# A twelve-part transformer on one core: one-hot routing, score pieces of 422, 422, 512 and 246, head pairs on rows in self attention, and two normalisations as one

**Profiler page.** How to read it: one execution, slowest core, us unless ns; L and a number is a source line. 1 busy time by engine, 2 the same in 40 slices (tenths; PEclk the granted TensorE clock), 3 DMA queues, 4 the chain that set the end, 5 groups by cost and what they waited for, 6 DMA issues and landing times. The chain is left out here.

```text
span 5024.1 us, 105344 instructions
## 1 busy us (share of the span) xinstructions
PE 4240.7 (84%) x42698; PEld 3189.1 (63%) x42698; DVE 2661.6 (53%) x5277; ACT 1804.4 (36%) x3793; POOL 712.2 (14%) x422
## 2 busy tenths in 40 slices
PE   5869999999874969999976679586899899997877
PEld 3649888889554856666632369442699666665465
DVE  5447777777245026555539822246333566664544
ACT  1225555555211324444523312120344344443111
POOL 0013222222001010000009610115122000001100
PEclk8789999999975989999988879798799999999985
DMA  1110000000011841111003268549111100000211
GB/s 59 38 32 17 17 17 20 21 17 1 30 49 63 317 152 46 51 42 42 16 25 86 70 265 302 205 146 119 51 43 40 34 22 22 29 16 36 70 42 34
DMA packets 185482, 339.59 MB, mean 68 GB/s; under 512 B 53379, under 2 KB 136660, under 8 KB 167156
## 3 DMA queue, kind: packets, MB, share of 16 engines
q1 hardware_dynamic: 175348, 318.88, 20.3%
q0 software_dynamic: 3072, 8.39, 0.5%
q10 hardware_dynamic: 6624, 6.03, 0.3%
HBM read 278.31 MB, written 31.60 MB: 62 GB/s over the span
## 5 line engine op out<-in xcount | busy, mean ns | idle before, releaser
L2691 DVE TENSOR_REDUCE block_max<-PS 128x1 f32<-128x512 f32 (+1 forms) x896 | 505.7, 627 | 299.8 <-PE PS L2551 299.0
L2640 ACT ACTIVATE probs_turned<-PS 128x512 f32<-128x512 f32 (+1 forms) x896 | 434.5, 571 | 562.4 <-PE PS L2572 562.3
L844 PE MATMUL PS<-context_turned,queries 128*128 128x512 f32 (+1 forms) x1536 | 362.3, 380 | 21.7 <-issue 17.0
L905 ACT CAST probs_turned<-PS 128x512 fp32r<-128x512 f32 (+1 forms) x512 | 232.2, 510 | 280.4 <-PE PS L856 280.4
L876 PE MATMUL PS<-probs_turned,context_part 128*128 128x256 f32 (+1 forms) x2496 | 330.7, 286 | 2.2 <-DVE weighted L953 2.2
L844 PEld LDWEIGHTS PS<-context_turned,queries 128*128 128x128 f32 x1536 | 274.3, 195 | 75.2 <-issue 20.5
L919 DVE TENSOR_TENSOR probs_turned<-PS,probs_turned 128x512 fp32r<-128x512 f32 (+1 forms) x512 | 276.6, 582 | 64.9 <-ACT probs_turned L905 62.9
L876 PEld LDWEIGHTS PS<-probs_turned,context_part 128*128 128x128 f32 (+1 forms) x2496 | 307.1, 189 | 2.4 <-DVE probs_turned L919 2.4
L2592 PEld LDWEIGHTS PS<-probs_turned,values 128*17 128x17 f32 x13312 | 191.5, 97 | 147.6 <-issue 120.9
L2551 PE MATMUL PS<-keys_turned,queries 32*128 32x512 f32 (+1 forms) x2048 | 241.2, 548 | 40.3 <-ACT probs_turned L2640 35.3
L911 ACT ACTIVATE probs<-PS,minus_max 128x1024 f32<-128x1024 f32 (+1 forms) x256 | 238.7, 933 | 81.8 <-DVE minus_max L964 80.7
(11 more groups left out here) (504 smaller groups left out, 7581.6 us busy)
## 6 DMA issues: line engine op xcount, KB each, us to landing
context_rows<-in_ctx SPq DMA_DIRECT2D x40, 768.0 KB
context_turned<-ctx_turned SPq DMA_DIRECT2D x32, 800.5 KB
routed_up<-in_L_ffn_W SPq DMA_DIRECT2D x23, 1024.0 KB, 7.6
routed_down<-in_L_ffn_W SPq DMA_DIRECT2D x23, 1024.0 KB, 5.0
routed_up<-in_L_ffn_wg_w SPq DMA_DIRECT2D x23, 1024.0 KB, 7.4
routed_second<-in_L_ffn_w_w SPq DMA_DIRECT2D x23, 1024.0 KB, 9.6
routed_down<-in_L_ffn_w_w SPq DMA_DIRECT2D x23, 1024.0 KB, 4.9
v_all<-v_turned SPq DMA_DIRECT2D x128, 128.0 KB, 20.4
```

The costliest lines, as they stand in the source:

```text
L844: last = nc.tensor.matmul(S[:, 512 * j:512 * j + cols], qs[a][:, v, p * P:(p + 1) * P], yT[b][:, v, 512 * j:512 * j + cols], start=(m == 0 ...
L2640: nc.scalar.activation(probs[0:kk, t % ring, i, 0:many].rearrange("p k c s -> p (k c s)"), PS[0:kk, bank_of("turned", t, i), 0:many * 2 * ...
L2691: nc.vector.tensor_reduce(part[:, b % 2, chunks[0]:chunks[-1] + 1, i, u // 2], bank, AX_X, ALU.max).then_inc(max_done.sem, 1)
```

**Timings so far.**

| | before |
|---|---|
| time, median | 5026.77 us |
| profiled execution, its own time / its span | 5025.88 / 5024.1 us |
| mean granted clock of TensorE (1 is full speed) | 0.903 |
| busy TensorE products / weight loads | 4240.7 us (84%) / 3189.1 us (63%) |
| busy VectorE / ScalarE / GpSimd | 2661.6 (53%) / 1804.4 (36%) / 712.2 us (14%) |
| stretch 400 to 1200 us (context attention): TensorE busy in each 100 us | 95.73 to 99.40 us |
| stretches with a self attention | 88 to about 190, 1460 to about 1540, 4725 to about 4800, about 4920 to 4990 us |
| stretches of the two routed layers | 1605 to 1838, 2900 to about 3235 us |

**Task.**

```python
def _layernorm(x, axis=-1, eps=1e-05):
    m = jnp.mean(x, axis=axis, keepdims=True)
    v = jnp.var(x, axis=axis, keepdims=True)
    return (x - m) / jnp.sqrt(v + eps)
...
# L0_xattn: causal self attention, then cross attention over 1601 context rows of width 128
x = _ln(xx, ln1_g, ln1_b)
x = x + _mha(x, x, ..., causal=True)      # 16 heads of 32
x = _ln(x, ln2_g, ln2_b)
return x + _mha(x, ee, ..., causal=False) # 16 heads of 32
# L0_attn: 8 pairs of heads of 16, values of 32
attn = jax.nn.softmax(scores, axis=-1).reshape(b, H, 2, n, n)
w_diff = attn[:, :, 0] - lam * attn[:, :, 1]
o = jnp.einsum('bhqk,bhkd->bhqd', w_diff, v)
# L3_attn: 16 heads of 64; L3_ffn: 8 heads of 32; both normalise x once more
probs = jax.nn.softmax(scores, axis=-1)
out = jnp.einsum('bhij,bhjd->bhid', probs, v)
# L1_attn also normalises its input again, and adds its own input: residual + y @ W_out
# L0_ffn and L1_ffn: 2 of 8 experts for each token
w, idx = jax.lax.top_k(logits, K)
gates = jnp.einsum('bske,bsk->bse', jax.nn.one_hot(idx, E, dtype=x.dtype), w)
a = jax.nn.gelu(jnp.einsum('bseh,ehf->bsef', h, W1) + b1, approximate=False)
y = jnp.einsum('bsef,efh->bseh', a, W2) + b2
out = jnp.einsum('bseh,bse->bsh', y, gates)   # L0_ffn: y + x inside
```

**Change tried.**

- `normalize(..., twice=True)` divides once by the root of (v + eps) + eps * v + eps * eps in place of two calls; where the once-normalised rows are also needed (L1_attn, L3_ffn), `add_normal` makes them and adds them to x on GpSimd beside a later linear layer. L0_xattn, L1_attn, L3_attn and L3_ffn use it.
- `self_attention` puts the two heads of a pair on the rows and the two batches on the columns. One 128x128 transpose turns a pair of heads of both batches, and 64x64 products with the values follow. The division is done while the outputs are read; four small products move the row sums to their rows. The tiles are read in place and not staged by DMA, the causal mask is on GpSimd, and the loops are written out.
- `context_attention` cuts the scores at 422, 844 and 1356 and the exponentials at 844.
- `routed_experts` works out each slot's tokens and gates by a product of one-hot matrices, fetches a slot's rows by one indirect DMA each, eight slots ahead, scales the result by the gate, and scatters it to token order by one indirect DMA each. The product of the gates with the second bias moves behind the last slot.

```diff
+        if kept is None:
+            moments, both = core.sb(own, "moments", [P, TILES, 2]), core.sb(own, "rstd", [P, 1, TILES])
+        else:
+            moments, both = kept
+        rstd = both[:, 0]
...
+                    if kept is not None:
+                        nc.vector.tensor_scalar(both[:, 1, at], moments[:, at, 1], EPS, None, ALU.add).then_inc(plain_ready.sem, 1)
+                        dve.wait_ge(plain_ready.sem, plain_ready.at(h + 1))
+                    if twice:
+                        ins = nc.vector.tensor_scalar(rstd[:, at], moments[:, at, 1], 1.0 + EPS, EPS * EPS, ALU.mult, ALU.add)
...
-                    nc.scalar.activation(rstd[:, at], rstd[:, at], ACT.Sqrt).then_inc(dev_ready.sem, 1)
+                    nc.scalar.activation(both[:, :, at], both[:, :, at], ACT.Sqrt).then_inc(dev_ready.sem, 1)
...
+def add_normal(core, block, room, moments, both):
+
+    nc, X, step = core.nc, core.X, core.semaphore("plain_step")
+    to = [P, TILES, DIM]
+
+    @block.gpsimd
+    def _(pool):
+        nc.gpsimd.tensor_tensor(room[:], X[:], moments[:, :, 0:1].broadcast_to(to), ALU.subtract).then_inc(step.sem, 1)
+        pool.wait_ge(step.sem, step.at(1))
+        nc.gpsimd.tensor_tensor(room[:], room[:], both[:, 1].unsqueeze(2).broadcast_to(to), ALU.mult).then_inc(step.sem, 1)
+        pool.wait_ge(step.sem, step.at(2))
+        nc.gpsimd.tensor_tensor(X[:], X[:], room[:], ALU.add).then_inc(step.sem, 1)
...
-            @block.sync
-            def _(sp):
-                def load_qk(i, u):
-                    sp.dma_start(qs[:, u], qT[:, :, bass.ds(i * P, P)]).then_inc(qk_staged[u].sem, 16)
...
+                    for j0 in range(0, pairs, groups):
+                        for turn in range(2):
+                            for y in range(2):
+                                for g in range(groups):
+                                    x = g % 2
+                                    j = j0 + (g // 2 + (groups // 2) * ((x + turn) % 2) if groups == 4 else (x + turn) % 2)
+                                    k = (2 * j + x) // groups
+                                    rows = slice(g * d, (g + 1) * d)
+                                    at = (j // groups) * P + y * SEQ
+                                    last = nc.tensor.matmul(PS[x * SEQ:(x + 1) * SEQ, j % groups, at:at + SEQ],
+                                                            qT[rows, k, tokens(i, y)], kT[rows, k, tokens(i, y)],
+                                                            start=True, stop=True)
...
-                    for pos in range(squares):
-                        h = head_of(pos)
-                        last = nc.tensor.matmul(O_ps[:, h * dv:(h + 1) * dv], turned_sb[:, pos, :],
-                                                vs[:, u, h * dv:(h + 1) * dv], start=True, stop=True)
-                    last.then_inc(o_ready.sem, 1)
...
+                    for x, y in ((0, 0), (0, 1), (1, 0), (1, 1)):
+                        out = PS[y * SEQ:(y + 1) * SEQ, sum_bank + x, sum_col:sum_col + pairs].rearrange("p (g k) -> p g k", k=deep)
+                        last = nc.tensor.matmul(out, core.ident[:, x * SEQ:(x + 1) * SEQ], total[:, i % 2, :, :, y], start=True, stop=True)
...
+                    for m in range(per_fill):
+                        j = f * per_fill + m
+                        last = nc.tensor.transpose(PS[:, t_bank + n % 2, m * P:(m + 1) * P],
+                                                   kept[:, i % 2, j % groups, j // groups].rearrange("p y t -> p (y t)"), core.ident[:])
+                    last.then_inc(turned.sem, 1)
...
+                    for j0 in range(f * per_fill, (f + 1) * per_fill, 2):
+                        for turn in range(2):
+                            for x in range(2):
+                                for y in range(2):
+                                    j = j0 + (y + turn) % 2
+                                    rows = slice(y * SEQ, (y + 1) * SEQ)
+                                    at = (j // 2 * 2 + x) * dv
+                                    h = j if diff else 2 * j + x
+                                    last = nc.tensor.matmul(PS[rows, o_bank + j % 2, at:at + dv], ET[rows, i % 2, j, x * SEQ:(x + 1) * SEQ],
+                                                            V[rows, i, h * dv:(h + 1) * dv], start=True, stop=True)
...
+                scores(0)
+                for i in range(TILES):
+                    if i + 1 < TILES:
+                        scores(i + 1)
+                    for f in range(tfills):
+                        turn_exps(i, f)
+                    sums(i)
+                    for f in range(tfills):
+                        output(i, f)
...
+                    nc.vector.tensor_tensor(E[:, i % 2], S, over_keys(top[:]), ALU.subtract).then_inc(shifted.sem, 1)
                     dve.wait_ge(exps.sem, exps.at(i + 1))
-                    then(nc.vector.tensor_reduce(total[:], E[:], AX_X, ALU.add))
-                    then(nc.vector.reciprocal(total[:], total[:]))
+                    if i >= 2:
+                        dve.wait_ge(moved.sem, moved.at(i - 1))
+                    nc.vector.tensor_reduce(total[:, i % 2], E[:, i % 2], AX_X, ALU.add).then_inc(summed.sem, 1)
...
-                    then(nc.vector.tensor_tensor(E[:], E[:], total[:].unsqueeze(3).broadcast_to([P, groups, per, SEQ]),
-                                                 ALU.mult))
-                    if mask is not None:
-                        Ef = E[:].rearrange("p g k t -> p (g k) t")
-                        then(nc.vector.tensor_tensor(Ef, Ef, mask[:].unsqueeze(1).broadcast_to([P, heads, SEQ]), ALU.mult))
...
-                            ins = nc.vector.tensor_copy(out, E[rows])
...
+                        nc.vector.tensor_tensor(by_bank(to), PS[:, o_bank + b, 0:pairs * dv].rearrange("p (q x n) -> p q x n", x=2, n=dv),
+                                                scale_of.unsqueeze(3).broadcast_to([P, pairs // 2, 2, dv]), ALU.mult).then_inc(o_taken.sem, 1)
...
+                            nc.gpsimd.tensor_tensor(kept[:, i % 2, :, k], E[:, i % 2, :, k],
+                                                    mask[:].unsqueeze(1).unsqueeze(1).broadcast_to([P, groups, 2, SEQ]),
+                                                    ALU.mult).then_inc(masked.sem, 1)
...
-    halves = (slice(0, 1024), slice(1024, KEYS))
+    cuts = ((0, 422), (422, 422), (844, 512), (1356, even - 1356))
+    halves = (slice(0, 844), slice(844, KEYS))
...
-                    cols = min(512, even - 512 * j)
+                    at, cols = cuts[j]
                     for m, (a, b) in enumerate(PRODUCTS):
-                        last = nc.tensor.matmul(S[:, 512 * j:512 * j + cols], qs[a][:, v, p * P:(p + 1) * P],
-                                                yT[b][:, v, 512 * j:512 * j + cols], start=(m == 0), stop=(m == 2))
+                        last = nc.tensor.matmul(PS[:, j, 0:cols], qs[a][:, v, p * P:(p + 1) * P],
+                                                yT[b][:, v, at:at + cols], start=(m == 0), stop=(m == 2))
...
-            pe.wait_ge(e_done.sem, e_done.at((it * per_turn + local) * 2 - 1 + half))
+            pe.wait_ge(e_done.sem, e_done.at((it * per_turn + local) * 2))
...
-                sp.wait_ge(scattered.sem, scattered.at(16 * 2 * TILES))
-                for n, some in enumerate(batches):
-                    sp.dma_start(xg[:, some[0]:some[-1] + 1, :],
-                                 bank.slot_rows[some[0] * P:(some[-1] + 1) * P].rearrange("(i p) d -> p i d", p=P)).then_inc(brought[n].sem, 16)
-                for i in range(1, SLOTS):
...
+                    sp.dma_start(yk[:, 2 * n:2 * n + 2].rearrange("p t k d -> p t (k d)"), pairs_in[:, 2 * n:2 * n + 2]).then_inc(gathered[n].sem, 16)
...
-                for t in range(TILES):
-                    for k in range(2):
-                        nc.gpsimd.indirect_dma_start(bank.slot_rows, bass.IndirectOffsetOnAxis(idx[:, k, t:t + 1], 0), rows[:, t, :],
-                                                     None).then_inc(scattered.sem, 16)
...
-                        nc.gpsimd.indirect_dma_start(yk[:, k, t, :], None, bank.slot_sums,
-                                                     bass.IndirectOffsetOnAxis(idx[:, k, t:t + 1], 0)).then_inc(gathered[t // 2].sem, 16)
...
+                def bring(i):
+                    nc.gpsimd.indirect_dma_start(xg[:, i % ahead, :], None, bank.row_table,
+                                                 bass.IndirectOffsetOnAxis(row_of[:, i:i + 1], 0)).then_inc(brought[i % ahead].sem, 16)
...
+                    nc.gpsimd.indirect_dma_start(bank.pair_rows, bass.IndirectOffsetOnAxis(place_of[:, i:i + 1], 0), ysb[:, i % 3, :],
+                                                 None).then_inc(stored[i % 3].sem, 16)
...
+                v.tensor_tensor(reached[:], flat2.unsqueeze(2).broadcast_to(wide), edges[:].unsqueeze(1).broadcast_to(wide),
```

(74 more changed lines are left out.)

366 lines of the change are left out of this document (189 added, 177 removed).

**Effect.** Run time went down by 3.8%.

The kernel after takes 4843.4 us (median of four runs, 4830.06 to 4845.96), against a median of 5035.41 us for the kernel before on the same chip: a ratio of 0.9622, with a 95% interval of 0.96 to 0.9644. That is faster by 3.8%, and 11 us above the 4832 us that was forecast, inside the range. One of the four executions of the kernel before fell in a slow state and took 7532.17 us; the ratio leaves it out, while the median of 5035.41 us counts it, and the other three took 5023.84 to 5044.05 us. Against the 5026.77 us from which the forecast was counted, the gain is 183 us.

What follows compares the result with a forecast made beforehand. Stages run one after the other, so each part was priced in its own stretch, nearly all gains reaching the end: 115 + 35 + 40 + 10 = 200 us, counted as 195 for new waits, giving 4832 us, range 4775 to 4930.

Steps and rivals of the forecast that it cites:

- Self attention, forecast 115 us: Four self attention layers: fewer VectorE passes shorten eight tiles in each, and layers start some 5 us earlier; together 115 us.
- The step: Self attention: VectorE is busy for most of a causal tile; about 6.5 us of its work remains, from 11.0 us.
- the starts of the four layers: Self attention: without staging and clearing, each layer starts some 5 us earlier.
- Normalisations, forecast 35 us: Four normalisations of about 9 us each go, with some adds: 35 us saved.
- that last cost: GpSimd's three passes for once-normalised rows hide behind the wide linear layer but not quite behind the narrow one; no separate size.
- Routing, forecast 40 us: Two routed layers: a short product and one gather bring the first slot about 15 us earlier, tail some 5; 40 us.
- Score pieces, forecast 10 us: Context attention, bounded by TensorE: evening out the score pieces gives 0 to 15 us, taken as 10.
- The feared price by columns: Context attention: if a short piece's price goes by columns, 246 cost 0.58 us, adding about 145 us over 128 steps.
- The rival with 5047 us: Short score pieces priced by columns and TensorE's small products holding self attentions to 50 us: about 5047 us; within 2%, chance 0.10.
- The surcharge of 145 us: Context attention: extra time over 128 steps if score pieces of 246 columns cost 0.58 us each, about 145 us.

**Why the prediction was right, and where its steps missed.**

The main cause of the gain is the new form of self attention: with the attention of before put back into the kernel after, it took 4968.8 us, a ratio of 0.986 to the kernel before instead of 0.962, so the attention makes about 121 of some 190 us. The forecast of 4832 us missed the measured 4843.4 by 11 us. Part of that closeness is luck: the attention gave somewhat more than its term, the normalisations 13 us less than theirs, a linear layer gave 10 us back, and stages whose code didn't change were 9 us shorter in the profile.

**Self attention, forecast 115 us, measured about 121.** The step was that VectorE's passes set a tile's length. For two of the four layers that is shown from both sides. With a needless pass of 1.22 us added to the kernel after, the tile of the differential layer went from 6.54 to 7.80 us and that of the layer of 64-wide heads from 6.22 to 7.48. With the division taken out of the kernel before, they went from 8.63 to about 7.4 and from 9.16 to 8.03; with half of its transposes and value products taken out instead, neither moved (8.62 and 9.16). Forecast were 6.7 us for both, measured 6.54 and 6.22.

The causal layer has two limits, and the forecast saw one. It sized the tile at 6.5 us from VectorE's passes. Measured were 8.6 and 7.9 us while TensorE's granted clock was 0.50, where scores, transposes, sums and value products take 8.2 us by their records, and 5.7 us once it was 1.00. The mean came out as forecast by these two errors against each other: the seven distances between row maxima fell from 76.8 to 46.3 us, 4.4 us a tile against 4.5. In the kernel before, without division and mask the seven distances fell by only 3 us, because TensorE then was the limit (busy for 70.8 of 75 us at a mean clock of 0.61, VectorE for 39.5); without half of the transposes and value products they fell by 8 us. Only the change of both engines' work at once gave the 30.5 us.

In the last layer the step was wrong in its mechanism: TensorE was the limit before and after. With half of the transposes and value products taken out of the kernel before, its tile fell from 6.93 to 5.22 us, and without the division it stayed at 6.92; in the kernel after, the added VectorE pass left it at 4.70 and doubled transposes made 5.56 us of it at nearly the same clock (0.53). Forecast was a tile of 4 us; measured were 4.70 at a granted clock of 0.50 (15.6 us less from first to last maximum). With each transpose done twice the clock rose in the middle of that layer, and a tile then took 3.44 us.

The other part of the term is the starts of the four layers without staging and clearing, forecast 20 us earlier in all and measured 15. The eighth tiles, from the last maximum to the next step, gave 26 us, more than their share of the distances.

**Normalisations, forecast 35 us, measured about 22.** This is the term that was mis-sized most. One saved normalisation measured 7.3 us in the first layer (18.42 to 11.15) and, with an addition, 9.3 us in L1_attn, against 9 forecast. In L3_attn it gave 0.8 us: the second normalisation of before ran while the weights of the queries were being loaded, and without it VectorE waits 7.42 us for that load. The forecast had assumed that nearly all of what a part gains reaches the end. In the last layer 6.9 us came off before the queries' layer and 2.3 us with an addition less at the end, and 4.2 us went to the linear layer of the keys (12.4 us from the start of the keys' to the start of the values' layer, against 8.2), beside which GpSimd now makes the once-normalised rows in passes of 3.6, 3.6 and 4.5 us. The forecast had named that last cost.

**What was given back, and not forecast.** The whole last stage gained only 13.6 us. Its output linear layer, 1.68 us a tile at clock 1.00 in the profile of the kernel before, took 3.15 us a tile at 0.50 in that of the kernel after: 10 us back over seven tiles. That isn't the new attention's doing: it also took 3.15 us with the old attention put back, and in the kernel before with only division and mask removed. Of the eight profiles only that of the kernel before has it at full clock. Why stays open.

**Routing, forecast 40 us, measured 19.5 + 21.0 = 40.5.** The parts were wrong. The first slot was forecast 15 us earlier and came 7.1 earlier; the tail was forecast 5 us shorter and was 12.1 us shorter. The head of the stage has a new chain in place of the sixteen scatters: one-hot inputs (3 us), their product (7.1 us, at a granted clock of 0.50), then the gather's issue and landing (6 us). Its inputs are made by two VectorE passes over `map_lanes` and one GpSimd pass over `map_tiles`. The first VectorE pass began at 1540.04, 0.01 us before GpSimd's, and took 1.22 us. The second began at 1541.18, while GpSimd worked until 1543.18, and took 3.09 us. The Trainium skill, "SBUF — State Buffer", section "Who interferes with whom", says that a VectorE instruction with two inputs in SBUF contends with a GpSimd instruction that reads SBUF. This trace agrees: the second pass lost 1.9 us and ended 1.1 us after GpSimd's. The stage didn't wait for it, as the product ran from 1543.24 to its end without a gap. The tail was undersized because all four waits for the indirect gathers (18 us in sum) went, not only the last.

**Score pieces, forecast 10 us.** A batch of eight steps took 55.5 us against 56.1 with the old cuts put back into the kernel after, 10 us over 16 batches. The times of the two kernels (4843.4 and 4856.1 us) go the same way, with overlapping intervals, and the stage as a whole varied by more than that between kernels with the same cuts (992 to 1015 us). The feared price by columns didn't come: a piece of 246 columns costs 0.186 us by busy time over count, not 0.58, and the sum of all pieces is 373.8 us against 373.2. TensorE's busy time in the stage fell all the same, from 956.3 us with the old cuts put back to 941.6; which products and which waits became shorter wasn't taken apart.

**The rival with 5047 us** needed both that price and attentions held to a gain of 50 us by many small products. The surcharge of 145 us that it used isn't what its own prices give: 384 pieces of 246 columns at 0.58 instead of 0.155 us are 163 us more, and 126 with the pieces of 422 priced at 422/512 of the price of 512. Neither condition holds. In the causal layer 64 value products of 64x64 on 32 columns take 2.06 us at full clock, 32 ns each, and 3.63 us at half clock, 57 ns each, where the kernel before needed 7.03 us at half clock for its 32 products of 128x128 on 32 columns, 220 ns each. The Trainium skill, "TensorEngine Tiling (Array Packing)", section "Key Properties", says that different tiles can load weights and multiply in parallel. The trace agrees: about four of the small products pass in the time of one large one.

**What to carry to other kernels.**

- Before pricing a pass that goes, put both engines' work for one tile side by side at the clock that this stretch is granted: where they are near each other, as in the causal layer, taking work off one of them gives little (3 us of 77 for VectorE's passes, 8 for TensorE's products), and taking it off both gave 30 us.
- Read TensorE's granted clock by stretch, before and after. In the causal layer the same code was held by TensorE at 0.50 (7.9 us a tile) and by VectorE at 1.00 (5.7 us).
- Before counting a pass that goes, look for what else runs beside it. In L3_attn a normalisation of 7.3 us gave 0.8 us, as the load of the weights then set the start.
- A sum of several parts can come out right by errors that cancel; stage lengths and single parts put back show which of them did what. Look at the same stage in several profiles first: unchanged code moved by 10 to 20 us here.

**What the runs showed of the hardware.**

- TensorE's clock stayed at half through work that kept it almost always busy. In the kernel after, the granted clock was 0.50 from 4760 to 4791 us, with TensorE busy for 28.58 of 31 us, and again from 4808 to 4832 us, busy for 23.84 of 24.
- Doing every transpose of self attention twice didn't lengthen the kernel: 4827.48 us, against 4843.4 without them. In the last layer the clock rose from 0.53 to 1.00 after three tiles, and a tile fell from 5.56 to 3.44 us; in the three profiles with the new attention as it is or with an added VectorE pass it didn't rise there. That the extra transposes are what raised it is not shown: it is one profile, the intervals of the times overlap slightly, in the causal layer the clock rose even earlier in a kernel without them, and the output linear behind the last layer was at 0.50 again.
- Executions of one kernel differ with the granted clock. Of 22 executions of the kernel before beside the experiments, eleven took 5018 to 5035 us at a mean clock of 0.902 to 0.904, and eleven took 5040 to 5058 us at 0.896 to 0.899.
- Busy time over count for float32r products of 128 rows: 0.307 us for 512 columns, 0.240 for 422 and 0.186 for 246 in the kernel after, 0.155 for 66 in the kernel before. In these figures a piece's price is nearer to a fixed part and a small rate than to its columns. These are times of pieces among others in the same pipeline, and in the kernel before a piece of 512 was 0.272 us.
